# Normed row tiles turned by VectorE from blocks moved in SBUF, in place of TensorE's transposes

**Profiler page.** The page is one execution under the profiler, slowest core; times in us unless marked ns, Lnnn a source line. Parts: engine busy times, 40 slices in busy tenths (PEclk is TensorE's granted clock), DMA queues, the critical chain, the costliest instruction groups (busy, mean ns, idle before and its releaser), DMA issues.

```text
span 897.1 us, 11660 instructions
## 1 busy us (share of the span) xinstructions
PE 855.6 (95%) x3894; PEld 715.9 (80%) x3894; DVE 539.1 (60%) x1065; ACT 261.3 (29%) x639; POOL 17.4 (2%) x28
## 2 busy tenths in 40 slices
PE   2879999999999999999999979999999999999998
PEld 1778888888888888888899958887887788787886
DVE  6786333335567777777545476556662866546674
ACT  0685233234232222222212122312222222312242
POOL 0110000000000000000000000000000000000000
PEclk9999999999999999999999989999999999999999
DMA  9940001200096777775200356515555355515571
GB/s 355 420 175 1 1 0 56 84 0 0 14 150 135 140 141 136 141 138 107 94 1 1 80 102 123 119 48 117 118 118 118 57 120 121 122 49 118 118 117 47
DMA packets 160114, 91.94 MB, mean 102 GB/s; under 512 B 135888, under 2 KB 135888, under 8 KB 155984
## 3 DMA queue, kind: packets, MB, share of 16 engines
q1 hardware_dynamic: 160080, 91.51, 43.9%
HBM read 66.33 MB, written 8.39 MB: 83 GB/s over the span
## 4 chain that ended last, share of the span: by engine, by line
PE 65%; DVE 12%; DMA 11%; issue 6%; ACT 4%; SPq 2%; DVEq 0%; ACTq 0%
PE bank L228 21%; PE bank L229 21%; PE bank L230 21%; DMA P_blk<-prob 8%; DVE P_T L786 4%; ACT prob L700 3%; DMA S<-in_adj 3%; DVE prob L1062 2%; SPq L238 2%; DVE ring_lo L791 2%; DVE junk L1067 1%; PE bank L431 1%; DVE S L835 1%; PE bank L359 0%; PE bank L348 0%
## 5 line engine op out<-in xcount | busy, mean ns | idle before, releaser
L228 PE MATMUL bank<-V,ring_hi 128*128 128x512 f32 x256 | 101.3, 396 | 7.3 <-DVE ring_lo L791 7.2
L228 PE MATMUL bank<-G_hi,ring_hi 128*128 128x512 f32 x256 | 100.4, 392 | 4.8 <-DVE G_lo L871 4.8
L228 PE MATMUL bank<-U,ring_hi 128*128 128x512 f32 x256 | 101.3, 396 | 0.2 <-DVE ring_lo L775 0.2
L229 PE MATMUL bank<-V,ring_hi 128*128 128x512 f32 x256 | 100.4, 392 | 0.0
L229 PE MATMUL bank<-G_lo,ring_hi 128*128 128x512 f32 x256 | 100.3, 392 | 0.0
L230 PE MATMUL bank<-V,ring_lo 128*128 128x512 f32 x256 | 100.1, 391 | 0.0
L230 PE MATMUL bank<-G_hi,ring_lo 128*128 128x512 f32 x256 | 100.1, 391 | 0.0
L230 PE MATMUL bank<-U,ring_lo 128*128 128x512 f32 x256 | 99.9, 390 | 0.0
L229 PE MATMUL bank<-U,ring_hi 128*128 128x512 f32 x256 | 99.7, 389 | 0.0
L230 PE MATMUL bank<-HT,q_T 128*128 128x512 f32 x256 | 99.6, 389 | 0.0
L228 PE MATMUL bank<-HT,q_T 128*128 128x512 f32 x256 | 99.6, 389 | 0.0
(11 more groups left out here) (128 smaller groups left out, 1428.1 us busy)
## 6 DMA issues: line engine op xcount, KB each, us to landing
S<-in_adj SPq DMA_DIRECT2D x16, 1024.0 KB, 20.4
A_blk<-in_adj SPq DMA_DIRECT2D x64, 256.0 KB, 4.8
prob<-in_adj SPq DMA_DIRECT2D x16, 1024.0 KB, 4.8
P_blk<-prob SPq DMA_DIRECT2D x60, 256.0 KB, 6.9
H<-in_x SPq DMA_DIRECT2D x4, 1024.0 KB, 13.8
x_in<-in_x SPq DMA_DIRECT2D x16, 256.0 KB, 2.6
x_scratch<-x_out SPq DMA_DIRECT2D x16, 256.0 KB, 2.0
x_in<-x_scratch SPq DMA_DIRECT2D x16, 256.0 KB, 2.7
```

What stands on the lines that cost most here:

```text
L228: nc.tensor.matmul(pe_out, hi_l, hi_r, start=first, stop=False)
L229: nc.tensor.matmul(pe_out, hi_l, lo_r, start=False, stop=False)
```

**Old kernel.**

| | us |
|---|---|
| median of 3 runs | 899.49 (898.97 to 899.65) |
| the profiled execution | 898.93 |
| its span | 897.1 |
| TensorE matmul busy | 855.6 (95%) |
| VectorE busy | 539.1 (60%) |
| ScalarE busy | 261.3 (29%) |
| in 340 to 380 us: TensorE, VectorE, ScalarE busy | 40.00, 30.10, 10.86 of 40.00 |
| in the same stretch: share of the DMA engines, granted clock | 0.74, 1.00 |

**Computes.**

```python
h = relu(layernorm(x))
s = adjacent_mat((adj + adj.T) * 0.5)            # dinv * (. + eye) * dinv
x = x + (adj @ s) @ h                            # _L0_gnn_ref
h = relu(layernorm(x))
q = h @ W_q.T + b_q;  k = h @ W_k.T + b_k;  v = h @ W_v.T + b_v
z = (q @ k.T) / sqrt(512) * adj
z = where(z == 0, -10000, z)
x = x + relu(softmax(z, axis=1) @ v)
```

**Patch.**

`normed` of tiles 0 to 14 is moved in SBUF by four DMAs from ScalarE's queue into `H_blk`, which holds 32-row blocks of it on the partitions; VectorE transposes the 32 x 32 blocks back into `normed`, and the relu and the low part read it there, one row later than before. Tile 15 is still transposed by TensorE. Since a block is picked with a stride of four, feature 4 p + a lies on partition p of part a; W_q's and W_v's columns and the evictions of `M_w` are read or written with that stride. `H_blk` shares its place with `bv_row`, whose load moves behind the phase.

```diff
+    H_blk = at("H_blk", [P, 4, P], f32, REG_R + 10 * KB + 512)
...
+    def by_feature(tile):
+        return tile.rearrange("p (k a) -> p a k", a=DT)
+
+    def by_tile(tile):
+        return tile.rearrange("p (a k) -> p a k", a=DT)
+
+    def features(tile, a):
+        return by_feature(tile)[:, a]
...
-            sp.dma_start(bv_row[:, :], b_v.partition_broadcast(P)).then_inc(bias_in, 16)
...
+            sp.wait_ge(h_T, NT - 1)
+            sp.dma_start(bv_row[:, :], b_v.partition_broadcast(P)).then_inc(bv_in, 16)
...
             def m_product(a):
-                rows = slice(a * P, (a + 1) * P)
                 for e in range(DT):
-                    last = three(Z[a][:, :], w_hi(0, e)[:, rows], w_lo(0, e)[:, rows], w_hi(1, e), w_lo(1, e),
+                    last = three(Z[a][:, :], features(w_hi(0, e), a), features(w_lo(0, e), a), w_hi(1, e), w_lo(1, e),
                                  e == 0, e == DT - 1)
...
                 for q in range(NQ):
-                    if q == 2 and (not isinstance(m, int) or m >= 1):
-                        transpose_h(m - 1, 1 - j)
                     pe.wait_ge(lo_ready, NQ * m + RING2 + q + 1)
...
+            def h_move(m, j):
+
+                act.wait_ge(norm_ready, m + 1)
+                for b in range(4):
+                    act.dma_start(H_blk[32 * b:32 * b + 32, :, :], normed[:, j, b * P:(b + 1) * P]).then_inc(hblk_in, 16)
+
             def h_hi(m, j):
                 act.wait_ge(h_T, m + 1)
-                nc.scalar.activation(HT[:, 0:DT, ds(m * P, P)], Z[j][:, :].rearrange("p (a n) -> p a n", a=DT),
+                turned = Z[j][:, :] if isinstance(m, int) and m == NT - 1 else normed[:, j, :]
+                nc.scalar.activation(HT[:, 0:DT, ds(m * P, P)], turned.rearrange("p (a n) -> p a n", a=DT),
                                      ACT.Relu).then_inc(hT_hi, 1)
 
             def phase2(m, j):
                 for q in range(1, NQ):
                     a_hi(m, q)
-                if not isinstance(m, int) or m >= 1:
-                    h_hi(m - 1, 1 - j)
                 if not isinstance(m, int) or m < NT - 1:
                     a_hi(m + 1, 0)
+                if not isinstance(m, int) or m >= 1:
+                    h_move(m - 1, 1 - j)
+                if not isinstance(m, int) or m >= 2:
+                    h_hi(m - 2, j)
...
+
+            h_hi(NT - 2, 0)
...
             def norm1(m, j):
 
                 dve.wait_ge(rstd_ready, m + 1)
+
                 if not isinstance(m, int) or m >= 2:
-                    dve.wait_ge(h_T, m - 1)
+                    dve.wait_ge(hT_lo, m - 1)
+
+                if not isinstance(m, int) or 1 <= m < NT - 1:
+                    dve.wait_ge(h_T, m)
...
+            def h_turn(m, j):
+
+                dve.wait_ge(hblk_in, 64 * m + 64)
+                dve.wait_ge(cdot_ready, m + 1)
+                nc.vector.transpose(normed[:, j, :].rearrange("p (a i g) -> p g a i", a=DT, g=4),
+                                    H_blk[:, :, :].rearrange("p g (k a) -> p g a k", a=DT)).then_inc(h_T, 1)
...
                 a_lo(m, 2)
+                if not isinstance(m, int) or m >= 2:
+                    h_turn(m - 2, j)
                 if later:
                     norm1(m - 1, 1 - j)
                 if more:
                     a_blocks(m + 1, 0, 1 - j)
                 a_lo(m, 3)
-                if later:
-                    h_lo(m - 1, 1 - j)
+                if not isinstance(m, int) or m >= 2:
+                    h_lo(m - 2, j)
                 if more:
                     a_blocks(m + 1, 1, 1 - j)
                     a_lo(m + 1, 0)
...
             stats1(NT - 1, 1)
             norm1(NT - 1, 1)
+            h_turn(NT - 2, 0)
+            h_lo(NT - 2, 0)
...
             q_lo(0, range(DT))
+            dve.wait_ge(bv_in, 16)
```

More of the change, by code:

```diff
@@ L188, in build @@
         h_T, hT_hi, hT_lo = sem("h_T"), sem("hT_hi"), sem("hT_lo")
+        hblk_in = sem("hblk_in")
+        bv_in = sem("bv_in")
         v_done = sem("v_done")
@@ L425, in transpose_h @@
                 pe.wait_ge(norm_ready, m + 1)
[L426 to L429, removed]
+                pe.wait_ge(wprod_lo, 2 * DT)
+                pe.wait_ge(h_T, m)
                 for a in range(DT):
-                    last = nc.tensor.transpose(Z[j][:, a * P:(a + 1) * P], normed[:, j, a * P:(a + 1) * P], ident[:, :])
+                    last = nc.tensor.transpose(Z[j][:, a * P:(a + 1) * P], features(normed[:, j, :], a), ident[:, :])
                 last.then_inc(h_T, 1)
@@ L453, in _ @@
                 for e in range(DT):
-                    last = nc.tensor.transpose(Z[a][:, e * P:(e + 1) * P], w_tile(2, e)[:, a * P:(a + 1) * P], ident[:, :])
+                    last = nc.tensor.transpose(Z[a][:, e * P:(e + 1) * P], features(w_tile(2, e), a), ident[:, :])
                 last.then_inc(wprod_done, 1)
@@ L664, in phase2 @@
                     a_hi(m, q)
-                if not isinstance(m, int) or m >= 1:
-                    h_hi(m - 1, 1 - j)
                 if not isinstance(m, int) or m < NT - 1:
                     a_hi(m + 1, 0)
+                if not isinstance(m, int) or m >= 1:
+                    h_move(m - 1, 1 - j)
+                if not isinstance(m, int) or m >= 2:
+                    h_hi(m - 2, j)
             for a in range(DT):
                 act.wait_ge(wprod_done, a + 1)
-                nc.scalar.activation(M_w[:, 0, a, :], Z[a][:, :], ACT.Copy, scale=SCALE).then_inc(wprod_hi, 1)
+                nc.scalar.activation(by_tile(M_w[:, 0, a, :]), by_feature(Z[a][:, :]), ACT.Copy, scale=SCALE).then_inc(wprod_hi, 1)
                 if a == DT - 2:
@@ L889, in bias_row @@
                 if (n, t) == (0, 0):
-                    dve.wait_ge(bias_in, 48)
+                    dve.wait_ge(bias_in, 32)
                     dve.wait_ge(w_in, 16 * 6)
@@ L953, in _ @@
             for a in range(DT):
-                blk = slice(a * P, (a + 1) * P)
-                nc.vector.scalar_tensor_tensor(junk[:, blk], TB[0][:, blk], SCALE, ident[:, :], ALU.mult, ALU.mult,
+                nc.vector.scalar_tensor_tensor(junk[:, a * P:(a + 1) * P], features(TB[0][:, :], a), SCALE, ident[:, :],
+                                               ALU.mult, ALU.mult,
                                                accum_out=qbias[:, a:a + 1]).then_inc(wsmall_ready, 1)
@@ L992, in norm1 @@
                                                accum_out=cbias[:, ds(m, 1)]).then_inc(cdot_ready, 1)
+            def h_turn(m, j):
[3 more added lines that the diff above has]
+                                    H_blk[:, :, :].rearrange("p g (k a) -> p g a k", a=DT)).then_inc(h_T, 1)
             def h_lo(m, j):
                 dve.wait_ge(hT_hi, m + 1)
-                nc.vector.scalar_tensor_tensor(HT[:, DT:2 * DT, ds(m * P, P)], Z[j][:, :].rearrange("p (a n) -> p a n", a=DT),
+                turned = Z[j][:, :] if isinstance(m, int) and m == NT - 1 else normed[:, j, :]
+                nc.vector.scalar_tensor_tensor(HT[:, DT:2 * DT, ds(m * P, P)], turned.rearrange("p (a n) -> p a n", a=DT),
                                                0.0, HT[:, 0:DT, ds(m * P, P)].bitcast(f32),
@@ L1022, in _ @@
                 dve.wait_ge(wprod_hi, a + 1)
-                nc.vector.scalar_tensor_tensor(M_w[:, 1, a, :], Z[a][:, :], SCALE, M_w[:, 0, a, :].bitcast(f32),
+                nc.vector.scalar_tensor_tensor(by_tile(M_w[:, 1, a, :]), by_feature(Z[a][:, :]), SCALE,
+                                               by_tile(M_w[:, 0, a, :].bitcast(f32)),
                                                ALU.mult, ALU.subtract).then_inc(wprod_lo, 1)
```

**Predicted.** TensorE was taken to set the second adjacency phase's pace, with a late ring_lo adding waits: 899.5 - 6.6 (transposes) + 28 (waits) + 1.5 (phase end) = 922 us, lowered to 919; 902 to 928 in 8 of 10 cases.

**After the run.** Run time went up by 6.2%.

| | before | after |
|---|---|---|
| median | 899.23 us (898.67 to 899.65, 4 runs) | 954.51 us (953.01 to 957.49, 4 runs) |
| ratio | | 1.0619, 95% interval 1.0593 to 1.0646 |
| span of the profiled execution | 897.1 us | 951.2 us |
| mean granted clock of TensorE | 0.994 | 0.971 |

The kernel is 6% slower: 55 us in the median, 54.1 us between the two spans. The range of the prediction ended at 928.

A forecast was written before the change was run, and what follows sets the result against it.

The forecast's parts named there:

- Which wait ends last: Second adjacency phase: TensorE's ring_lo comes last, behind copy, four issues, relu, h_lo and transpose; new wait in 13 rows.
- The length of the wait: Second adjacency phase: ring_lo ready 4.9 us after batch 2, batch 3 ends at 2.72; about 2.2 us a row, 28 us.
- What a batch costs after the wait: TensorE, second adjacency phase: a batch of 12 row products takes 2.72 us; the sum has no term for a lower clock.
- Leaning below the own sum: Whole kernel: forecast set at 919 us, below the sum of 922, because issues may be shorter on ScalarE's queue.
- The transposes' 6.6 us: TensorE, second adjacency phase: four transposes of 0.44 us a tile removed for 15 tiles, 6.6 us, the most to gain.
- q's low part: End of the phase: norm, turn, relu and h_lo of tile 14 stand ahead of the first q tile, about 1.5 us.

**Why the direction was right and the size wrong.**

The main cause of the measured outcome: VectorE's `h_lo` (the low part of HT) stands ahead of the `ring_lo` that TensorE needs next, and it waits for a relu that ScalarE reaches only after 2.5 us of DMA issues. TensorE, which sets the pace of this phase, stood still for 36.0 us in place of 0.2, and ran at the lower clock after most of these waits. With ScalarE's relu alone moved ahead of the copy and the issues the kernel took 899.65 us, against 954.51 as changed and 899.04 before. With only the four moves and the relu behind them put into the kernel before, where TensorE still transposes and VectorE turns nothing, it took 952.71 us.

- **Which wait ends last: right.** The prediction followed the order on ScalarE and VectorE (copy, four issues, relu, `h_lo`, transpose, `ring_lo`) and found one new wait a row in 13 rows. The trace has that chain, operation by operation, and each of two reorderings that break it brought the kernel to within 1% of before: 899.65 us with ScalarE's relu ahead of the issues, 906.70 with VectorE's `h_lo` behind the `ring_lo`.
- **The length of the wait: too short.** 4.9 us were taken from the end of batch 2 to the `ring_lo`, which left 2.2 us a row and 28 us in all. Measured were 5.4 us from the first copy's start, 2.70 us in that row, and 36.0 us of idle time. In rows the loss was larger still: the three rows with a long wait and the full clock took 14.0 us on average, 3.2 above four batches of 2.72, which is 41 us in 13 rows. The issues have the largest part in the late `ring_lo`: a move of 64 KB was priced at 0.548 us, by one of 256 KB from SyncE's queue, but took 0.623 us, and four held the queue for 2.52 us in place of 2.2. (The 0.63 us taken for VectorE's plain transpose was not in the lines it was taken from, which show 0.70; that is 0.07 us a row.) The page "DMA: Bandwidth & Descriptors" of the Trainium skill says, under "Issuing engines are not separate DMA queues", that spreading DMAs over engines saves only the issuing sequencer's time, usually small beside the transfer. One issue here agrees with that, 0.62 us against a median of 2.7 us from issue to landing. But four stand one behind the other, 2.52 us, and moving them to SyncE's queue brought the kernel from 954.51 to 905.81 us: 49 of the 55 us hung on the sequencer's time.
- **What a batch costs after the wait: the step that failed.** The sum put this cost at nothing: it left TensorE's batches at 2.72 us after as before the wait, since the rows it used all had a clock of 1.00. Behind a wait of 2.70 us a batch took 4.4 us at a granted clock of 0.65, and in the next row 5.5 us at 0.50. The first three rows with a long wait, all at full clock, took 14.1, 13.9 and 14.1 us, against 11.4 before; the nine that followed took 15.8 on average, 16 us more in all. Over 260 to 480 us the clock was 0.91, which is 0.09 x 220 = 20 us at most, since it was also low while TensorE stood idle. The page "TensorE: Matmul & The Clock Gate" of the Trainium skill, in its section "Wait — 56ns, not 53.3ns?", gives a start-to-start of 426.7 ns for 512 columns on the cold array. The trace agrees: at a clock of 0.50 the matmuls started 427 ns apart. At 1.00 they started 227 ns apart.
- **Leaning below the own sum: wrong.** The sum was 922; it was lowered to 919 because the issues "may be shorter on ScalarE's queue". They were longer, 0.623 us against the 0.548 taken. With the loss of the waits in rows and of the clock as measured the same sum reads 899.5 - 6.6 + 41 + 16 + 1.5 = 951; about 3 us of the 954.5 stay open.
- **The transposes' 6.6 us: right as the most that could come back, but no order tried here brought any.** With the relu first the kernel was level with before (ratio 1.0006). There one `ring_lo` a row was 0.3 us late, 13 times, on a VectorE that no longer paused ahead of it, with 1.1 us of turn added; and TensorE waited 1.7 us for q's low part, which stands behind tile 14's turn, relu and low part. The prediction had both, the first as covered by the larger wait and the second as 1.5 us.
- **Not the cause of the 55 us:** the DMA traffic, the strided transpose and the strides in the weights. All of them stayed in the kernel that took 899.65 us.

The first row of the phase began 1.3 us later in the changed kernel's trace than before. In two other kernels with the same strided weights it was 0.1 us, in the one with the moves on SyncE's queue 1.8, so that this is not a price of the strides; its cause stays open.

**What to carry to other kernels.**

Before an in-order engine is given DMAs to issue, count the issues' time as its work, and look for whoever waits for the instruction behind them; a relu that, ahead of the issues, ended 1.4 us before its reader started became the last link of TensorE's chain behind 2.5 us of them. When a consumer in the same program order isn't urgent, put it behind the one that is, on both engines. And price a new wait on TensorE twice, once as idle time and once as the batches behind it at the lower clock: here 36 us of waits brought 16 us more.

**What the runs showed that was not expected.**

- The clock fell at ten of the changed kernel's waits of 2.3 to 3.0 us between batches at full rate, for two of them to 0.65 and 0.50 over the batch behind. With the moves on SyncE's queue there were 13 waits of 0.6 us, and it stayed at 1.00 over 180 us. The first three long waits in the changed kernel (2.30, 2.68 and 2.90 us) left it at 1.00 too, so nearly the same wait doesn't cost the same each time.
- The cost of the clock differs between kernels with nearly the same waits. In the changed kernel a slow batch stood behind 10 of 13 long waits; with the moves and the late relu put into the kernel before, behind 6 of 14, though its waits are 39.2 us in all against 36.0. What decides it was not tried.
- An issue of a 64 KB move within SBUF holds ScalarE's queue no shorter than one of 256 KB holds SyncE's: 623 against 548 ns. Issued from SyncE's queue the same 64 KB moves held it for 604 ns, so most of the price goes with the move and not with the queue.
